# MLP rows normed on ScalarE, gate parts turned an iteration later, and more buffers under the weighed rows and the blur

## The chip, the cores and the metric

The kernel runs on one core of a Trainium2 chip. The metric is the device time of one execution in microseconds, the median of 3 runs.

## The reference, cut to what matters

```python
# each image: 64 pixels x 32 channels; in the first block 16 tokens x 128 features
x = x + L0_conv(ln_c(x))                 # embedding, attention, then this MLP:
    hn2 = _ln(h, n2_g, n2_b)
    h = h + gelu(hn2 @ w1 + b1) @ w2 + b2
t = to_tokens(x)
    p = softmax(ln(t) @ router_w + router_b); top_p, top_i = top_k(p, 2); top_p /= sum(top_p)
    expert_out = einsum("bnd,edc->bnec", ln(t), expert_w) + expert_b
t = t + sum_k top_p[k] * expert_out[top_i[k]]
x = x + blur5x5(ln_c(x))                 # one 5x5 kernel for all channels
t = t + recurrence(ln(t))                # batch-normed projection, then 64 steps of a sigmoid recurrence
```

## The kernel before

The program has three phases, each a block with one instruction stream for each engine: attention, rows (the MLP, the experts and the blur), recurrence. The change lies in the rows phase. The 512 images lie as 8 pairs of groups (`PAIR = 8`), each 128 partitions x 1024 elements of f32, and stay on the chip. A loop of 19 iterations is a software pipeline: in iteration i, `stages(i)` gives the pair at each stage. The MLP (`a`) runs in iterations 0 to 7, the norm before the router (`f`) one iteration behind, the choice of the two experts (`g`) two behind; from iteration 8 the experts (`m`), their addition and norm (`n`), the blur (`b`) and the last norm (`c`) follow. Each engine works its stream strictly in the order written, and semaphores hold an instruction until its operands are there, so the place of a call in the loop decides whose wait holds up what. Each of the 8 experts of a pair takes a `gate` (TensorE spreads the gates into banks 4 and 5), a `weigh` (VectorE multiplies them with the rows) and a `share` (TensorE multiplies the weighed rows with the expert's weights).

Of the kernel before, what the change touches and what calls it, by code (L numbers as in the profile page):

```python
# [20 lines left out]
T = 4  # L21
# [682 lines left out]
def rows_phase(core, w, d, blur, select, ident16, banks, XA, H2, XN3T, stats):  # L704
# [6 lines left out]
                  " u_bn u_aggr u_var rsq u_normed u_turned uT_kept up_done gelu_done down_done u_summed u_res x1_done"  # L711
# [6 lines left out]
    with ExitStack() as tmp:  # L718
# [7 lines left out]
        var, rs, tmp_p, tmp_t = (sb(n, NV) for n in ("var", "rs", "tmp_p", "tmp_t"))  # L726
# [7 lines left out]
        mT, x2a, xb, yb = hn, hnT, res, mid  # L734
# [25 lines left out]
        def stages(i):  # L760
            return [p if 0 <= p < PAIR else None for p in (i, i - 1, i - 2, i - PAIR, i - PAIR - 1, i - PAIR - 2, i - PAIR - 3)]

        with nc.Block() as block:
# [6 lines left out]
            def _(pe):  # L770
# [31 lines left out]
                def turn_e(p):  # L802

                    if p:
                        pe.wait_ge(s["choose"], (p - 1) * CHOOSE + 2)
                        pe.wait_ge(s["parts_kept"], p)
                    for l in range(2):
                        pe.wait_ge(s["e_normed"], 2 * p + l + 1)
                        for t in range(T):
                            at = l * W + t * P  # L810
                            mm = pe.transpose(bank(6 + l)[:, t * P:t * P + P], xe[:, at:at + P], ident)
                    mm.then_inc(s["e_turned"], 1)

                def route(p):
                    pe.wait_ge(s["e_kept"], p + 1)
                    if p == 0:
                        pe.wait_ge(s["mix_set"], 1)
                    for k in range(2 * T):
                        at = p * N2 + k * P
                        mm = pe.matmul(bank(6)[:, k * 32:k * 32 + 32], XA[:, at:at + P], w["mix"][:, E * C:E * C + 32],  # L820
                                       start=True, stop=True)
                    mm.then_inc(s["routed"], 1)

                def turn_parts(p):
                    pe.wait_ge(s["parts"], p + 1)
                    pe.wait_ge(s["e_kept"], p + 1)
                    if p == 0:
                        pe.wait_ge(s["ident_cast"], 1)
                    if p == PAIR - 1:
                        pe.wait_ge(s["x2a_done"], 2)  # L830
# [15 lines left out]
                def share(p, e):  # L846
# [9 lines left out]
                    for t in range(T):  # L856
                        for j in range(PPT):
                            r = slice(32 * j, 32 * j + 32)
                            src = yb[r, (e % 2) * N2:(e % 2) * N2 + N2].rearrange("p (l t n) -> p l t n", l=2, t=T)[:, :, t, :]
# [4 lines left out]
                def turn_m(p, c):  # L864
# [4 lines left out]
                    if p == 1:  # L869
                        pe.wait_ge(s["parts_kept"], PAIR)  # L870
# [8 lines left out]
                def blur_rows(p, last):  # L879
# [11 lines left out]
                    for j in range(PPT):  # L891
                        for k in range(4):
                            r = slice(32 * k, 32 * k + 32)
                            src = x2a[r, :].rearrange("p (l j n) -> p l j n", l=2, j=PPT)[:, :, j, :]
# [34 lines left out]
                pe.matmul(bank(5)[:, 0:288], w["block"][:, :], w["mix"][:, :], start=True, stop=True).then_inc(s["mix_summed"], 1)  # L929
# [3 lines left out]
                for i in range(2 * PAIR + 3):  # L933
                    a, f, g, m, n, b, c = stages(i)
# [24 lines left out]
                    if m is not None:  # L959
                        share(m, 0)  # L960
                        gate(m, 2)
                        share(m, 1)
                        gate(m, 3)
                    if b is not None:
                        turn_x2(b, n, c)
                    if m is not None:
                        share(m, 2)
# [3 lines left out]
                    if a is None and g is not None:  # L971
                        turn_parts(g)
# [4 lines left out]
                    if m is not None:  # L977
                        share(m, 4)
# [10 lines left out]
            def _(act):  # L989
                def gelu(g):  # L990
                    q, k = g // 4, g % 4
                    act.wait_ge(s["up_done"], g + 1)
                    if g >= 4:
                        act.wait_ge(s["down_done"], g - 3)
                    act.activation(mid[:, (g % 4) * W:(g % 4) * W + W], bank(1 + g % 3), ACT.Gelu,  # L995
                                   bias=w["b1"][:, k:k + 1]).then_inc(s["gelu_done"], 1)

# [67 lines left out]
                act.activation(blur[:, :], blur[:, :], ACT.Exp, scale=scale2[:, :]).then_inc(s["dist_exp"], 1)  # L1065
                load_table(act, "gelu")
                keep_uT(0)
                gelu(0)
                gelu(1)
                for i in range(2 * PAIR + 3):  # L1070
                    a, f, g, m, n, b, c = stages(i)
                    if a is not None:
                        keep_uT(2 * a + 1)
                        for k in range(8):
                            if k == 1 and f is not None:
                                square("e", xe, sqe, f)
                            if k == 4 and a + 1 < PAIR:
                                keep_uT(2 * a + 2)
                            if k == 5 and g is not None:
                                half_tanh(g)  # L1080
                            if k == 7 and g is not None:
                                keep_parts(g)
                            if 8 * a + k + 2 < STEPS:
                                gelu(8 * a + k + 2)
                        if f is not None:
                            keep_xT(f)
# [16 lines left out]
                    if a is None and g is not None:  # L1103
                        keep_parts(g)
# [12 lines left out]
            def _(pool):  # L1117
# [8 lines left out]
                def scale_e(p):  # L1126
                    pool.wait_ge(s["rsq"], RSQRT_STEPS * (p + 3))
                    pool.wait_ge(s["e_squared"], p + 1)
                    for l in range(2):
                        rstd = rs[:, 2 * T + l * G:2 * T + (l + 1) * G]  # L1130
# [29 lines left out]
                def center_b(p):  # L1160
# [3 lines left out]
                    for l in range(2):  # L1164
                        mean = small["b"]["mean"][:, l * G:(l + 1) * G]
                        pool.tensor_tensor(groups(half(xb, l)), groups(half(x2a, l)), widen(mean, 2, C), ALU.subtract)\
# [24 lines left out]
                for i in range(2 * PAIR + 3):  # L1191
                    a, f, g, m, n, b, c = stages(i)
# [6 lines left out]
                    if g is not None:  # L1199
                        split(g)  # L1200
# [4 lines left out]
                    if b is not None:  # L1205
                        center_r(b)
                    if n is not None:
# [5 lines left out]
            def _(dve):  # L1213
                def stats_u(p):

                    at = lambda k: p * N2 + k * D
                    for k in range(2 * T):
# [10 lines left out]
                def rsqrt_of(lo, hi, n):  # L1228
                    rsqrt(dve, rs[:, lo:hi], var[:, lo:hi], tmp_p[:, lo:hi], tmp_t[:, lo:hi], s["rsq"], n)

                def norm_u(q):
                    dve.wait_ge(s["rsq"], RSQRT_STEPS * (q // 2 + 1))
                    if q >= 2:
                        dve.wait_ge(s["u_turned"], q - 1)
                    for t in range(T):
                        k = (q % 2) * T + t
                        last = dve.tensor_scalar(hn[:, k * D:k * D + D], H2[:, q * W + t * D:q * W + t * D + D],  # L1237
                                                 mv[:, 2 * k:2 * k + 1], rs[:, k:k + 1], ALU.subtract, ALU.mult)
                    last.then_inc(s["u_normed"], 1)
# [78 lines left out]
                def weigh(p, e):  # L1318
                    if p == 0 and e == 0:
                        dve.wait_ge(s["down_done"], STEPS)  # L1320
                    if E * p + e >= 2:
                        dve.wait_ge(s["shared"], E * p + e - 1)
                    for l in range(2):
                        dve.wait_ge(s[f"spread{l}"], E * p + e + 1)
                        at = (e % 2) * N2 + l * W
                        dve.tensor_tensor(yb[:, at:at + W], bank(4 + l), XA[:, p * N2 + l * W:p * N2 + l * W + W], ALU.mult)\  # L1326
                           .then_inc(s[f"weighed{l}"], 1)

                def add_experts(p):

                    if p:
                        dve.wait_ge(s["blurred"], p)
                    for l in range(2):
                        dve.wait_ge(s["mo_turned"], 2 * p + l + 1)
                        dve.tensor_tensor(half(x2a, l).rearrange("p (j t c) -> p j t c", j=PPT, t=T),
# [32 lines left out]
                rsqrt_of(0, 2 * T, 0)  # L1368
                norm_u(0)
                norm_u(1)  # L1370
# [4 lines left out]
                dve.scalar_tensor_tensor(out=w["mix"][:, :], in0=bank(5)[:, 0:288], scalar=-1.0 / C, in1=w["mix"][:, :],  # L1375
# [9 lines left out]
                for i in range(2 * PAIR + 3):  # L1385
                    a, f, g, m, n, b, c = stages(i)
# [6 lines left out]
                    ahead = a is not None and a + 1 < PAIR  # L1393
                    if ahead:
                        stats_u(a + 1)
                    if g is not None:
                        choose_first(g)
                    if f is not None:
                        variance_e(f)
                    if ahead or f is not None:  # L1400
                        lo, hi = 0 if ahead else 2 * T, NV if f is not None else 2 * T
                        if ahead:
                            dve.wait_ge(s["u_var"], a + 2)
                        rsqrt_of(lo, hi, i + 1)
# [17 lines left out]
                    if g is not None:  # L1422
                        weights(g)
                    if n is not None:
                        variance("b", sqb, 1e-6, n)
                    if m is not None:
                        weigh(m, 4)
                    if n is not None:
# [11 lines left out]
                    if ahead:  # L1440
                        norm_u(2 * a + 3)
                    if a == PAIR - 1:
                        add_mlp(2 * a + 1)
# [224 lines left out]
```

## Time and profile before

| | before |
|---|---|
| median of 3 runs (lowest, highest) | 871.33 us (869.22, 872.4) |
| the profiled execution's time / its span | 864.82 us / 863.0 us |
| busy over the span: TensorE / VectorE / ScalarE / GpSimd | 609.1 / 567.5 / 307.4 / 238.1 us |
| granted TensorE clock, mean | 0.855 of full speed |
| MLP part of the rows phase: first to last `down` matmul (L798) | 339.5 to 542.0 us |
| 441 to 466 us (one stretch of the MLP part): TensorE / VectorE / ScalarE / GpSimd busy, clock | 17.79 / 17.18 / 8.93 / 8.22 of 25 us, 0.98 |
| 650 to 675 us (one stretch of the expert part): the same | 17.57 / 18.81 / 9.50 / 8.21 of 25 us, 0.93 |
| recurrence, 760 to 863 us: the same | 82.85 / 37.46 / 52.16 / 12.65 of 103 us, 0.86 |
| a norm of the MLP rows on VectorE (L1237), 128x128, x64 | 32.9 us, 575 ns each |
| ScalarE, 128x64 x128 (L1517) / 128x256 x32 (L410) / 128x512 x64 (L995) | 310 / 560 / 687 ns each |

An engine's busy time is what it worked, and its waits are told by the instruction that ended them. The engines of the rows phase are all idle for part of each iteration, so the order of events in one iteration says more than the busy shares.

### The profile page before, as it was taken

To read this page: it belongs to the slowest core of one execution; us is meant where nothing else is said; L and a number is where in the kernel's file an instruction comes from. 1 tells how busy PE (TensorE), PEld (TensorE's weight loads), DVE (VectorE), ACT (ScalarE), POOL (GpSimd) and SP (SyncE) were. 2 spreads that over 40 slices of the span, in tenths; PEclk is the share of its full clock that TensorE was granted. 3 is DMA by queue.
4 is the path that set the end of the run, shared out by engine and by line. 5 is a ranking of instruction groups with operands and counts; after the bars stand their busy time and mean duration, and the time that the engine had idled before them with its cause. 6 is when DMAs were issued, how large, how long until landed. Compare 5 with 4: busy or idle time off the path is not lost. (4 is left out here: it accounts for less than half of the span.)

```text
span 863.0 us, 16397 instructions
## 1 busy us (share of the span) xinstructions
PE 609.1 (71%) x6325; PEld 425.5 (49%) x6365; DVE 567.5 (66%) x1655; ACT 307.4 (36%) x673; POOL 238.1 (28%) x237
## 2 busy tenths in 40 slices
PE   3377696866957755796787677674667677665998
PEld 3265574654746543564565556331333343342786
DVE  3787877888688347656876666756777767741343
ACT  2143252542434322332343333112223433444455
POOL 0323223232232302323434435202233323331000
PEclk9696997988889586989999989666899989986998
DMA  6200000000000010000000000000000000000111
GB/s 230 99 2 1 1 0 0 0 0 0 0 0 2 1 38 1 0 1 1 0 1 1 1 0 1 2 1 2 2 2 2 3 2 2 2 2 0 50 74 74
DMA packets 2799, 12.91 MB, mean 15 GB/s; under 512 B 305, under 2 KB 561, under 8 KB 2097
## 3 DMA queue, kind: packets, MB, share of 16 engines
q1 hardware_dynamic: 2736, 12.06, 3.7%
q8 instruction: 42, 0.69, 0.3%
q14 instruction: 21, 0.16, 0.1%
HBM read 7.86 MB, written 4.19 MB: 14 GB/s over the span
## 5 line engine op out<-in xcount | busy, mean ns | idle before, releaser
L1326 DVE TENSOR_TENSOR f_mid<-banks,XA 128x512 f32<-128x512 f32 x128 | 82.1, 683 | 28.6 <-remote 22.7
L798 PEld LDWEIGHTS banks<-pack,f_mid 128*128 128x128 f32 x512 | 73.0, 206 | 33.9 <-issue 33.4
L238 PE MATMUL banks<-pack,a_xc 128*128 128x128 f32 x128 | 27.1, 363 | 77.7 <-DVE a_xc L541 64.6
L788 PE MATMUL banks<-f_hnT,pack 128*128 128x512 f32 x128 | 74.6, 670 | 0.9 <-ACT f_hnT L1002 0.9
L843 PE MATMUL banks<-f_pT,select 128*128 128x512 bf16 x89 | 38.4, 457 | 49.4 <-DVE f_mid L1326 44.1
L798 PE MATMUL banks<-pack,f_mid 128*128 128x128 f32 x512 | 72.6, 289 | 0.0
L995 ACT ACTIVATE f_mid<-banks,pack 128x512 f32<-128x512 f32 x64 | 43.8, 687 | 75.2 <-PE banks L788 74.1
L238 PEld LDWEIGHTS banks<-pack,a_xc 128*128 128x128 f32 x128 | 19.4, 184 | 82.4 <-DVE a_xc L541 69.4
L860 PE MATMUL banks<-f_mid,pack 32*32 32x256 f32 x2048 | 52.7, 445 | 6.6 <-DVE f_mid L1326 5.8
L1244 DVE TENSOR_TENSOR H<-banks,f_res 128x512 f32<-128x512 f32 x16 | 11.0, 687 | 63.6 <-PE banks L798 63.6
L843 PEld LDWEIGHTS banks<-f_pT,select 128*128 128x128 bf16 x128 | 10.1, 102 | 80.8 <-DVE f_mid L1326 67.7
L1550 DVE TENSOR_TENSOR H<-XA,Y 128x128 f32<-128x128 f32 x64 | 23.8, 373 | 37.5 <-ACT Y L1517 37.5
L410 ACT ACTIVATE a_xnT<-banks,pack 128x256 f32<-128x256 f32 x32 | 16.3, 560 | 86.6 <-PE banks L238 86.6
L1517 ACT ACTIVATE Y<-banks,r_bias 128x64 f32<-128x64 f32 x128 | 33.3, 310 | 26.9 <-PE banks L1500 26.1
L1492 PE MATMUL banks<-XN3T,r_wxsT 128*128 128x128 f32 (+1 forms) x124 | 40.1, 413 | 0.0
L1500 PE MATMUL banks<-Y,pack 128*128 128x64 f32 x256 | 39.4, 277 | 0.8 <-ACT Y L1517 0.7
L1500 PEld LDWEIGHTS banks<-Y,pack 128*128 128x128 f32 x256 | 34.0, 193 | 10.9 <-ACT Y L1517 10.2
L1123 POOL TENSOR_TENSOR f_xe<-H,f_emean 128x512 f32<-128x512 f32 x16 | 16.4, 1048 | 75.7 <-DVE f_emean L1252 75.7
L779 PE MATMUL banks<-pack,f_hn 128*128 128x128 f32 x64 | 12.8, 335 | 32.9 <-DVE f_hn L1237 32.9
L493 POOL TENSOR_TENSOR a_hr<-a_hv,a_half 128x8 f32<-128x8 f32 x8 | 13.1, 1636 | 77.5 <-DVE a_hv L164 77.5
L1237 DVE TENSOR_SCALAR f_hn<-H,f_mv,f_rs 128x128 f32<-128x128 f32 x64 | 32.9, 575 | 0.3
L255 PE MATMUL banks<-a_xnT,pack 128*128 128x256 f32 x128 | 32.9, 411 | 0.0
(227 smaller groups left out, 1470.4 us busy)
## 6 DMA issues: line engine op xcount, KB each, us to landing
XA<-in_x SPq DMA_DIRECT2D x4, 1024.0 KB, 4.9
out<-H SPq DMA_DIRECT2D x7, 512.0 KB, 2.6
pack<-in_pack SPq DMA_DIRECT2D x1, 1547.5 KB, 6.5
pack<-in_pack SPq DMA_DIRECT2D x1, 626.0 KB, 5.0
pack<-in_pack SPq DMA_DIRECT2D x1, 579.0 KB, 3.8
f_select<-in_select SPq DMA_DIRECT2D x1, 512.0 KB, 4.2
out<-H SPq DMA_DIRECT2D x1, 384.0 KB, 2.3
f_dist<-in_dist SPq DMA_DIRECT2D x1, 256.0 KB, 2.8
```

Of the source, the lines that this page charges most:

```text
L238: mm = pe.transpose(dst[:, t * P:t * P + P], src[:, t * P:t * P + P], ident)
L255: mm = pe.matmul(dst[:, :, :, odd], w["pew"][:, (2 * odd + dy) * D:(2 * odd + dy + 1) * D], src[:, :, dy, :], start=(dy == 0), stop=(dy == 1))
L788: pe.matmul(bank(1 + g % 3), w["w1"][:, k * P:k * P + P], half(hnT, q % 2), start=True, stop=True)\
L798: mm = pe.matmul(bank(4 + q % 2)[:, t * D:t * D + D], mid[:, at:at + P], w["w2"][:, k * D:k * D + D], start=(k == 0 and t == 0), stop=(k = ...
L843: pe.matmul(bank(4 + l), select[:, e * P:e * P + P], pT[:, p * N2 + l * W:p * N2 + l * W + W], start=True, stop=True).then_inc(s[f"spread{ ...
L860: mm = pe.matmul(bank(j)[32 * t:32 * t + 32, 0:256], w["mix"][r, e * C:e * C + C], src, start=(e == 0), stop=(e == E - 1), skip_group_chec ...
L995: act.activation(mid[:, (g % 4) * W:(g % 4) * W + W], bank(1 + g % 3), ACT.Gelu, bias=w["b1"][:, k:k + 1]).then_inc(s["gelu_done"], 1)
L1237: last = dve.tensor_scalar(hn[:, k * D:k * D + D], H2[:, q * W + t * D:q * W + t * D + D], mv[:, 2 * k:2 * k + 1], rs[:, k:k + 1], ALU.sub ...
L1326: dve.tensor_tensor(yb[:, at:at + W], bank(4 + l), XA[:, p * N2 + l * W:p * N2 + l * W + W], ALU.mult)\
L1492: pe.matmul(slots(h, n, count), wxsT[:, :], steps(XN3T)[:, n // PPT, n % PPT:n % PPT + count, h * 32:h * 32 + 32, :], start=(n % GR == 0), ...
L1500: pe.matmul(slots(h, n, 1), w["vT"][:, :], Y[:, (n - 1) % YS, h * HALF:h * HALF + HALF], start=False, stop=True, skip_group_check=True).th ...
L1517: act.activation(Y[:, n % YS, h * HALF:h * HALF + HALF], slots(h, n, 1), ACT.Sigmoid, bias=bias[:, 0:1]).then_inc(s[f"y_done{h}"], 1)
```

## The change

The norm of the MLP rows leaves VectorE: ScalarE computes `rs * x + shift`, with `shift = -mean * rs` from one small VectorE instruction. The statistics of a pair (`stats_u`, `root`) are taken two iterations ahead instead of one, so `rs` and `shift` have two halves. The turn of the gate parts gets a stage of its own (`h`, three behind `a`), and `route` moves ahead of the last `down`. Three buffers hold weighed rows instead of two, and two hold the rows under the blur instead of one; `add_experts` moves up on VectorE, `gate(m, 1)` goes ahead of the blur on TensorE.

```diff
-            return [p if 0 <= p < PAIR else None for p in (i, i - 1, i - 2, i - PAIR, i - PAIR - 1, i - PAIR - 2, i - PAIR - 3)]
+            return [p if 0 <= p < PAIR else None for p in (i, i - 1, i - 2, i - 3, i - PAIR, i - PAIR - 1, i - PAIR - 2, i - PAIR - 3)]
...
-        mT, x2a, xb, yb = hn, hnT, res, mid
+        mT, xb = hn, res
+        ring, rows2 = (mid[:, 0:N2], mid[:, N2:2 * N2], sqe[:, :]), (hnT[:, :], xe[:, :])
...
 @block.tensor
                     if a is not None:
                         turn_u(2 * a + 1)
                         for k in range(8):
                             if k == 4 and a + 1 < PAIR:
                                 turn_u(2 * a + 2)
-                            if k == 6 and g is not None:
-                                turn_parts(g)
-                            if k == 7 and f is not None:
+                            if k == 1 and h is not None:
+                                turn_parts(h)
+                            if k == 6 and f is not None:
                                 turn_e(f)
                             if 8 * a + k + 2 < STEPS:
                                 up(8 * a + k + 2)
+                            if k == 7 and f is not None:
+                                route(f)
                             down(8 * a + k)
-                        if f is not None:
-                            route(f)
                     if m is not None:
                         gate(m, 0)
                     if n is not None:
                         turn_m(n, c)
+                    if m is not None:
+                        gate(m, 1)
                     if b is not None:
                         blur_rows(b, min(b + 2, PAIR))
                     if m is not None:
-                        gate(m, 1)
+                        gate(m, 2)
                     if c is not None:
                         turn_r(c, n)
                     if m is not None:
                         share(m, 0)
-                        gate(m, 2)
                         share(m, 1)
                         gate(m, 3)
+                        share(m, 2)
                     if b is not None:
                         turn_x2(b, n, c)
...
 @block.scalar
+                def norm_u(q):
+                    p = q // 2
+                    act.wait_ge(s["u_shift"], p + 1)
+                    if q >= 2:
+                        act.wait_ge(s["u_turned"], q - 1)
+                    for t in range(T):
+                        k = (q % 2) * T + t
+                        at = (p % 2) * NV + k
+                        last = act.activation(hn[:, k * D:k * D + D], H2[:, q * W + t * D:q * W + t * D + D], ACT.Identity,
+                                              scale=rs[:, at:at + 1], bias=shift[:, (p % 2) * 2 * T + k:(p % 2) * 2 * T + k + 1])
+                    last.then_inc(s["u_normed"], 1)
...
                         for k in range(8):
+                            if k == 4 and a + 1 < PAIR:
+                                keep_uT(2 * a + 2)
+                            if 8 * a + k + 2 < STEPS:
+                                gelu(8 * a + k + 2)
+                            if k == 0 and a + 1 < PAIR:
+                                norm_u(2 * a + 2)
+                            if k == 1 and h is not None:
+                                keep_parts(h)
+                            if k == 2 and f is not None:
                                 square("e", xe, sqe, f)
                             if k == 4 and a + 1 < PAIR:
+                                norm_u(2 * a + 3)
+                            if k == 6 and f is not None:
+                                keep_xT(f)
...
 @block.gpsimd: split(g) goes behind residual(2 * a + 1), center_b and center_r
...
 @block.vector
                 def weigh(p, e):
-                    if E * p + e >= 2:
-                        dve.wait_ge(s["shared"], E * p + e - 1)
+                    if E * p + e >= 3:
+                        dve.wait_ge(s["shared"], E * p + e - 2)
...
                 def add_experts(p):
-                    if p:
-                        dve.wait_ge(s["blurred"], p)
+                    if p >= 2:
+                        dve.wait_ge(s["blurred"], p - 1)
...
                     if f is not None:
-                        if f < PAIR - 1:
-                            add_mlp(2 * f + 1)
+                        add_mlp(2 * f + 1)
                         total_e(f)
                     if m is not None:
                         weigh(m, 0)
-                    ahead = a is not None and a + 1 < PAIR
-                    if ahead:
-                        stats_u(a + 1)
                     if g is not None:
                         choose_first(g)
+                    ahead = i + 2 < PAIR
+                    if ahead:
+                        stats_u(i + 2)
+                    if n is not None:
+                        add_experts(n)
+                    if m is not None:
+                        weigh(m, 1)
                     if f is not None:
                         variance_e(f)
...
                     if n is not None:
-                        add_experts(n)
-                        total("b", x2a[:, :], n)
+                        total("b", rows2[n % 2], n)
+                    if m is not None:
+                        weigh(m, 2)
                     if b is not None:
                         dve.wait_ge(s["x2_kept"], b + 1)
                         total("r", x2[:, :], b)
-                    if m is not None:
-                        weigh(m, 1)
-                        weigh(m, 2)
-                    if ahead:
-                        norm_u(2 * a + 2)
...
-                    if ahead:
-                        norm_u(2 * a + 3)
```

## Rows read from the trace of the kernel before

**Rows 1.** Waits from 270 to 560 us; columns: total us, times, longest.
```profile
PE banks L779 <- DVE f_hn L1237: 32.9, 7, 8.0
...
PE banks L832 <- POOL f_parts L1158: 14.6, 6, 4.1
```

**Rows 2.** Timeline of an MLP iteration: start, duration in us, engine, line, work, [idle before].
```profile
435.85 0.69 DVE L1244 TENSOR_TENSOR H<-banks,f_res 128x512 f32<-128x512 f32 x1 [6.93 <-PE banks L798]
...
447.49 2.69 DVE L1237 TENSOR_SCALAR f_hn<-H,f_mv,f_rs 128x128 f32<-128x128 f32 x4
447.53 2.05 POOL L1131 TENSOR_TENSOR f_xe<-f_xe,f_rs 128x512 f32<-128x512 f32 x2 [4.99 <-DVE f_rs L108]
```

**Rows 3.** Timeline of an expert iteration, where the blur stands.
```profile
653.61 1.29 DVE L1326 TENSOR_TENSOR f_mid<-banks,XA 128x512 f32<-128x512 f32 x2 [1.30 <-remote]
654.42 0.86 PEld L876 LDWEIGHTS banks<-pack,f_hn 128*128 128x128 f32 x8 [1.20 <-ACT f_hn L1037]
...
658.29 1.29 DVE L1335 TENSOR_TENSOR f_hnT<-banks,H 128x512 f32<-128x512 f32 x2 [3.39 <-PE banks L895]
```

More of the change, by code:

```diff
@@ L725, in rows_phase @@
         NV = 2 * T + G2
-        var, rs, tmp_p, tmp_t = (sb(n, NV) for n in ("var", "rs", "tmp_p", "tmp_t"))
+        var, tmp_p, tmp_t = (sb(n, NV) for n in ("var", "tmp_p", "tmp_t"))
+        rs, shift = sb("rs", 2 * NV), sb("shift", 4 * T)
         es1, emean = sb("es1", G2), sb("emean", G2)
@@ L805, in turn_e @@
                         pe.wait_ge(s["choose"], (p - 1) * CHOOSE + 2)
-                        pe.wait_ge(s["parts_kept"], p)
+                    if p >= 2:
+                        pe.wait_ge(s["parts_kept"], p - 1)
+                    if p == 0:
+                        pe.wait_ge(s["mix_set"], 1)
                     for l in range(2):
@@ L825, in turn_parts @@
                     pe.wait_ge(s["parts"], p + 1)
-                    pe.wait_ge(s["e_kept"], p + 1)
+                    pe.wait_ge(s["e_kept"], min(p + 2, PAIR))
                     if p == 0:
                         pe.wait_ge(s["ident_cast"], 1)
+                    if p >= PAIR - 2:
+                        pe.wait_ge(s["x2a_done"], 2 * (p - PAIR + 3))
                     if p == PAIR - 1:
-                        pe.wait_ge(s["x2a_done"], 2)
+                        pe.wait_ge(s["x2T_kept"], 1)
                     for k in range(2 * T):
@@ L868, in turn_m @@
                         pe.wait_ge(s["choose"], (PAIR - 1) * CHOOSE + 2)
-                    if p == 1:
-                        pe.wait_ge(s["parts_kept"], PAIR)
+                    if p <= 2:
+                        pe.wait_ge(s["parts_kept"], PAIR - 2 + p)
                     if c:
@@ L928, in _ @@
                 pe.wait_ge(s["dist_clamped"], 1)
-                pe.matmul(bank(5)[:, 0:288], w["block"][:, :], w["mix"][:, :], start=True, stop=True).then_inc(s["mix_summed"], 1)
+                pe.matmul(bank(7)[:, 0:288], w["block"][:, :], w["mix"][:, :], start=True, stop=True).then_inc(s["mix_summed"], 1)
                 turn_u(0)
@@ L933, in _ @@
                 for i in range(2 * PAIR + 3):
-                    a, f, g, m, n, b, c = stages(i)
+                    a, f, g, h, m, n, b, c = stages(i)
                     if a is not None:
@@ L966, in _ @@
                     if m is not None:
-                        share(m, 2)
                         gate(m, 4)
@@ L970, in _ @@
                         gate(m, 5)
-                    if a is None and g is not None:
-                        turn_parts(g)
+                        share(m, 4)
+                    if a is None and h is not None:
+                        turn_parts(h)
                     if a is None and f is not None:
@@ L1065, in _ @@
                 act.activation(blur[:, :], blur[:, :], ACT.Exp, scale=scale2[:, :]).then_inc(s["dist_exp"], 1)
+                norm_u(0)
                 load_table(act, "gelu")
+                norm_u(1)
                 keep_uT(0)
@@ L1070, in _ @@
                 for i in range(2 * PAIR + 3):
-                    a, f, g, m, n, b, c = stages(i)
+                    a, f, g, h, m, n, b, c = stages(i)
                     if a is not None:
@@ L1074, in _ @@
                         for k in range(8):
-                            if k == 1 and f is not None:
+                            if k == 4 and a + 1 < PAIR:
[7 more added lines that the diff above has]
+                            if k == 2 and f is not None:
                                 square("e", xe, sqe, f)
                             if k == 4 and a + 1 < PAIR:
-                                keep_uT(2 * a + 2)
-                            if k == 5 and g is not None:
+                                norm_u(2 * a + 3)
+                            if k == 6 and f is not None:
+                                keep_xT(f)
+                            if k == 7 and g is not None:
                                 half_tanh(g)
[L1081 to L1086, printed above, removed]
                     if a is None and f is not None:
@@ L1102, in _ @@
                         guess("b", n)
-                    if a is None and g is not None:
-                        keep_parts(g)
+                    if a is None and h is not None:
+                        keep_parts(h)
                     if b is not None:
@@ L1126, in scale_e @@
                 def scale_e(p):
-                    pool.wait_ge(s["rsq"], RSQRT_STEPS * (p + 3))
+                    pool.wait_ge(s["rsq"], RSQRT_STEPS * (p + 4))
                     pool.wait_ge(s["e_squared"], p + 1)
                     for l in range(2):
-                        rstd = rs[:, 2 * T + l * G:2 * T + (l + 1) * G]
+                        at = ((p + 3) % 2) * NV + 2 * T + l * G
+                        rstd = rs[:, at:at + G]
                         pool.tensor_tensor(groups(half(xe, l)), groups(half(xe, l)), widen(rstd, 2, C), ALU.mult)\
@@ L1165, in center_b @@
                         mean = small["b"]["mean"][:, l * G:(l + 1) * G]
-                        pool.tensor_tensor(groups(half(xb, l)), groups(half(x2a, l)), widen(mean, 2, C), ALU.subtract)\
+                        pool.tensor_tensor(groups(half(xb, l)), groups(half(rows2[p % 2], l)), widen(mean, 2, C), ALU.subtract)\
                             .then_inc(s["b_centered"], 1)
@@ L1191, in _ @@
                 for i in range(2 * PAIR + 3):
-                    a, f, g, m, n, b, c = stages(i)
+                    a, f, g, h, m, n, b, c = stages(i)
                     if f is not None:
@@ L1206, in _ @@
                         center_r(b)
+                    if g is not None:
+                        split(g)
                     if n is not None:
@@ L1216, in stats_u @@
                     at = lambda k: p * N2 + k * D
+                    if p:
+                        dve.wait_ge(s["u_shift"], p)
                     for k in range(2 * T):
@@ L1226, in stats_u, with root @@
                                       1e-5, None, ALU.add).then_inc(s["u_var"], 1)
[L1228 to L1239, printed above, removed]
+                def root(lo, hi, n):
+                    at = (n % 2) * NV
+                    if n >= 2 and lo == 0:
+                        dve.wait_ge(s["u_normed"], 2 * n - 2)
+                    if n >= 5:
+                        dve.wait_ge(s["e_normed"], 2 * (n - 4))
+                    rsqrt(dve, rs[:, at + lo:at + hi], var[:, lo:hi], tmp_p[:, lo:hi], tmp_t[:, lo:hi], s["rsq"], n)
+                    if lo == 0:
+                        dve.wait_ge(s["rsq"], RSQRT_STEPS * (n + 1))
+                        at2 = (n % 2) * 2 * T
+                        dve.scalar_tensor_tensor(out=shift[:, at2:at2 + 2 * T], in0=mv[:, :].rearrange("p (t k) -> p t k", k=2)[:, :, 0],
+                                                 scalar=-1.0, in1=rs[:, at:at + 2 * T], op0=ALU.mult, op1=ALU.mult)\
+                           .then_inc(s["u_shift"], 1)
                 def add_mlp(q):
@@ L1320, in weigh @@
                         dve.wait_ge(s["down_done"], STEPS)
-                    if E * p + e >= 2:
-                        dve.wait_ge(s["shared"], E * p + e - 1)
+                    if E * p + e >= 3:
+                        dve.wait_ge(s["shared"], E * p + e - 2)
                     for l in range(2):
                         dve.wait_ge(s[f"spread{l}"], E * p + e + 1)
-                        at = (e % 2) * N2 + l * W
-                        dve.tensor_tensor(yb[:, at:at + W], bank(4 + l), XA[:, p * N2 + l * W:p * N2 + l * W + W], ALU.mult)\
+                        dve.tensor_tensor(half(ring[(E * p + e) % 3], l), bank(4 + l), XA[:, p * N2 + l * W:p * N2 + l * W + W], ALU.mult)\
                            .then_inc(s[f"weighed{l}"], 1)
                 def add_experts(p):
-                    if p:
-                        dve.wait_ge(s["blurred"], p)
+                    if p >= 2:
+                        dve.wait_ge(s["blurred"], p - 1)
                     for l in range(2):
                         dve.wait_ge(s["mo_turned"], 2 * p + l + 1)
-                        dve.tensor_tensor(half(x2a, l).rearrange("p (j t c) -> p j t c", j=PPT, t=T),
+                        dve.tensor_tensor(half(rows2[p % 2], l).rearrange("p (j t c) -> p j t c", j=PPT, t=T),
                                           bank(6 + l).rearrange("p (j t c) -> p j t c", j=PPT, t=T),
@@ L1367, in _ @@
                 dve.wait_ge(s["u_var"], 1)
-                rsqrt_of(0, 2 * T, 0)
-                norm_u(0)
-                norm_u(1)
+                root(0, 2 * T, 0)
+                stats_u(1)
+                dve.wait_ge(s["u_var"], 2)
+                root(0, 2 * T, 1)
                 dve.wait_ge(s["mix_summed"], 1)
@@ L1400, in _ @@
                     if ahead or f is not None:
-                        lo, hi = 0 if ahead else 2 * T, NV if f is not None else 2 * T
                         if ahead:
-                            dve.wait_ge(s["u_var"], a + 2)
-                        rsqrt_of(lo, hi, i + 1)
+                            dve.wait_ge(s["u_var"], i + 3)
+                        root(0 if ahead else 2 * T, NV if f is not None else 2 * T, i + 2)
                     if n is not None:
-                        add_experts(n)
-                        total("b", x2a[:, :], n)
+                        total("b", rows2[n % 2], n)
+                    if m is not None:
+                        weigh(m, 2)
                     if b is not None:
@@ L1427, in _ @@
                         weigh(m, 4)
+                    if g is not None:
+                        weights(g)
                     if n is not None:
@@ L1439, in _ @@
                         weigh(m, 7)
-                    if ahead:
-                        norm_u(2 * a + 3)
-                    if a == PAIR - 1:
-                        add_mlp(2 * a + 1)
 def recurrence_phase(core, w, d, select, banks, X2T, XN3T, stats, H2, out):
```

17 lines of the change are left out of this document (5 added, 12 removed).

## The prediction

> No single engine bounds the rows phase: in either part TensorE and VectorE are busy about 18 of 25 us, and the length of an iteration is set by where their ordered streams wait for each other.
>
> In the MLP part TensorE waits 32.9 us for rows normed by VectorE and 14.6 us for the gate parts [rows 1]. The norm that it waits for starts at 447.49, only after the statistics and roots [rows 2]. With ScalarE norming a pair ahead and the parts an iteration later, both waits, 47.5 us, leave the path. ScalarE takes on 64 instructions, which I estimate at 0.4 us each between its 128x64 and 128x256 rows, some 3 us an iteration of which it works 9 in 25; that fits. But the router's norm stays inside the iteration: from `add_mlp` at 435.85 to the scaled rows at 449.58 it takes 13.7 us [rows 2], VectorE's statistics still stand in it, and TensorE will now ask for it a step earlier. I expect this chain to take back about half, leaving 3.5 us gained in each of 7 iterations: 24.5 us.
>
> In the expert part VectorE sits idle 3.39 us before `add_experts`, since the single buffer must first be blurred, though the rows were turned about 2.8 us earlier (654.42 plus 1.1) [rows 3]. Two buffers and the earlier gate fill this wait. VectorE's own 18.8 of 25 us and TensorE's ordered gates keep some of it: I take 2 us in each of 7 iterations, 14 us. The start, with a second pair's statistics and norms on ScalarE ahead of the first turn, may cost 2 us.
>
> Sum: 871.3 - 24.5 - 14 + 2 = 834.8 us, so about 835.
>
> The strongest way to the other side: ScalarE's bursts of four norms hold GELUs back on TensorE's path, 1.6 us twice in each of 7 iterations (22 us), and the router's chain gives back the whole 47.5 us while the blur's gain goes to the gates: 871 + 22 = 893 us at worst, more likely near 880.
>
> I predict 835 us, with 815 to 860 holding it 8 times in 10; chances 0.90 faster by over 0.5%, 0.05 within 0.5%, 0.05 slower.

## The result and the profile after

The changed kernel took 785.75 us (median of 4 runs, 776.42 to 788.67) against 870.28 us (869.0 to 872.4) for the kernel before: ratio 0.8991, 95% interval 0.891 to 0.9072, so about 85 us faster. That is outside the predicted range of 815 to 860 us.

The profiled execution, the fastest of the four, took 776.42 us and spans 774.6 us, 88.4 us less than before. Two stretches hold 88.0 us of it:

| | before | after | difference |
|---|---|---|---|
| start to the first `down` weight load | 339.5 us | 340.4 us | +0.9 us |
| MLP part: first to last `down` weight load | 339.5 to 542.0: 202.5 us | 340.4 to 488.7: 148.3 us | -54.2 us |
| expert part: first weight load of `gate` to the last of `share` | 544.3 to 752.4: 208.1 us | 490.0 to 664.3: 174.3 us | -33.8 us |
| from there to the end | 110.6 us | 110.3 us | -0.3 us |

The step from the MLP part to the expert part, not in the table, fell from 2.3 to 1.3 us.

The busy times changed much less: TensorE 609.1 to 592.9 us, VectorE 567.5 to 542.2, ScalarE 307.4 to 331.0. What went is waiting, and with it half-speed matmuls: in the MLP part TensorE's busy time fell from 153.9 to 141.8 us, so 12.1 of the 54.2 us are matmuls that ran faster and 42.1 are idle time. The stages by window show one full MLP iteration, from one `add_mlp` of the odd group to the next. Before (columns: stretch, length, busy us and count of TensorE, its weight loads, VectorE, ScalarE, GpSimd, then granted clock, DMA share, GB/s):

```profile
435.85:463.55 27.70, 20.48 (x120) 15.41 (x120) 19.82 (x59) 9.95 (x15) 10.91 (x12) 0.94 0.00 1
```

After, the same stretch of the loop and then one iteration of the expert part:

```profile
412.87:432.40 19.53, 18.66 (x122) 14.14 (x121) 17.30 (x52) 12.90 (x22) 11.68 (x13) 1.00 0.00 1
606.04:626.23 20.19, 17.34 (x367) 8.61 (x365) 17.51 (x33) 9.22 (x18) 8.24 (x8) 1.00 0.01 3
```

The MLP iteration went from 27.70 to 19.53 us; TensorE is now busy for 18.66 of them, at the full granted clock. ScalarE is busy for 12.90 us, 3 more than before.

The waits from 366 us on, which leave out the first iteration, are the answer to [rows 1]. Before, from 366 to 541 us, TensorE waited 39.6 us for normed rows and for the gate parts, 6.6 us in each of 6 iterations:

```profile
PE banks L779 <- DVE f_hn L1237: 25.0, 6, 6.7
PE banks L832 <- POOL f_parts L1158: 14.6, 6, 4.1
```

After, from 366 to 489 us, both lines are gone; what TensorE waits for is the router's normed rows, 6.3 us in total:

```profile
PE banks L816 <- POOL f_xe L1157: 6.3, 14, 0.9
PE banks L823 <- ACT XA L1033: 0.2, 1, 0.2
```

The timeline of the same iteration answers to [rows 2]: the last addition at 412.87, the roots done at 423.77 (L108), the scaled rows from 423.85, and TensorE turning the first half at 425.04 after a wait of 0.40 us:

```profile
423.57 0.20 DVE L108 SCALAR_TENSOR_TENSOR f_rs<-f_tmp_p,f_rs 128x40 f32<-128x40 f32 x1
...
423.85 2.24 POOL L1157 TENSOR_TENSOR f_xe<-f_xe,f_rs 128x512 f32<-128x512 f32 x2 [3.93 <-DVE f_rs L108]
423.89 1.29 DVE L1319 SCALAR_TENSOR_TENSOR f_lg<-f_sel,f_d 128x256 f32<-128x256 f32 x1
...
425.04 0.63 PE L816 MATMUL banks<-pack,f_xe 128*128 128x128 f32 x4 [0.40 <-POOL f_xe L1157]
...
432.40 0.69 DVE L1274 TENSOR_TENSOR H<-banks,f_res 128x512 f32<-128x512 f32 x1 [0.59 <-PE banks L800]
```

In the expert part, the lines that answer to [rows 3]: the experts' addition (L1364) now waits 0.29 us, not 3.39, and runs beside the blur (L894, L900) instead of behind it; the next spread (L848) is ahead of the blur.

```profile
604.47 1.29 DVE L1355 TENSOR_TENSOR f_mid<-banks,XA 128x512 f32<-128x512 f32 x2 [1.30 <-PE banks L848]
605.28 1.09 PE L881 MATMUL banks<-pack,f_hn 128*128 128x128 f32 x8 [0.70 <-ACT f_hn L1056]
606.04 1.29 DVE L1364 TENSOR_TENSOR f_hnT<-banks,H 128x512 f32<-128x512 f32 x2 [0.29 <-PE banks L881]
606.21 0.59 PE L848 MATMUL banks<-f_pT,select 128*128 128x512 bf16 x2
606.74 2.01 PE L894 MATMUL banks<-f_res,blur 32*128 32x256 f32 x32
607.37 1.29 DVE L1355 TENSOR_TENSOR f_sqe<-banks,XA 128x512 f32<-128x512 f32 x2
```

The attention phase, which the change does not touch, took some 10 us longer in two of the experiments' profiled executions (the MLP part began at 349.1 and 350.0 us, at a granted clock of 0.76 and 0.78 from 20 to 310 us) than in all the others (338.5 to 340.7 us, at 0.83), so the parts are compared by their own lengths in the traces and a difference of 10 us between two totals alone is not read as an effect.

The parts' own lengths repeat well where nothing in them was changed: the MLP part took 148.3, 147.8 and 147.9 us in three kernels with the same MLP code, the expert part 174.3, 176.4 and 176.7 us in three with the same expert code.

### The profile page after: what moved, and what is told of

It reads as the page before. It is cut to its first block and busy times, and to the rows that moved or that the text cites. A ratio compares the mean times of both kernels' runs of the same rounds, so it can differ in the third digit from the quotient of the medians.

```text
span 774.6 us, 16462 instructions
## 1 busy us (share of the span) xinstructions
PE 592.9 (77%) x6365; PEld 411.5 (53%) x6365; DVE 542.2 (70%) x1610; ACT 331.0 (43%) x737; POOL 242.8 (31%) x237
## 5 line engine op out<-in xcount | busy, mean ns | idle before, releaser
L800 PEld LDWEIGHTS banks<-pack,f_mid 128*128 128x128 f32 x512 | 66.8, 192 | 27.3 <-issue 26.4
L790 PE MATMUL banks<-f_hnT,pack 128*128 128x512 f32 x128 | 68.4, 619 | 2.5 <-ACT f_hnT L1021 2.5
L800 PE MATMUL banks<-pack,f_mid 128*128 128x128 f32 x512 | 68.1, 276 | 0.0
L1355 DVE TENSOR_TENSOR f_mid<-banks,XA 128x512 f32<-128x512 f32 x86 | 55.3, 684 | 12.4 <-PE banks L848 11.5
L848 PE MATMUL banks<-f_pT,select 128*128 128x512 bf16 x128 | 45.8, 413 | 22.5 <-DVE f_mid L1355 15.4
L865 PE MATMUL banks<-f_mid,pack 32*32 32x256 f32 x1376 | 34.2, 413 | 7.6 <-DVE f_mid L1355 6.8
L848 PEld LDWEIGHTS banks<-f_pT,select 128*128 128x128 bf16 x128 | 10.9, 99 | 53.6 <-DVE f_mid L1355 29.2
L617 DVE TENSOR_TENSOR a_vblk<-banks,pack 128x512 f32<-128x512 f32 x32 | 22.1, 692 | 13.9 <-PE banks L299 10.7
L1355 DVE TENSOR_TENSOR f_sqe<-banks,XA 128x512 f32<-128x512 f32 x42 | 27.0, 684 | 5.4 <-PE banks L848 5.1
L1013 ACT ACTIVATE f_hn<-H,f_shift,f_rs 128x128 f32<-128x128 f32 x64 | 26.2, 481 | 7.6 <-DVE f_shift L1267 7.6
```

The source lines that it names most:

```text
L790: pe.matmul(bank(1 + g % 3), w["w1"][:, k * P:k * P + P], half(hnT, q % 2), start=True, stop=True)\
L800: mm = pe.matmul(bank(4 + q % 2)[:, t * D:t * D + D], mid[:, at:at + P], w["w2"][:, k * D:k * D + D], start=(k == 0 and t == 0), stop=(k = ...
L848: pe.matmul(bank(4 + l), select[:, e * P:e * P + P], pT[:, p * N2 + l * W:p * N2 + l * W + W], start=True, stop=True).then_inc(s[f"spread{ ...
L865: mm = pe.matmul(bank(j)[32 * t:32 * t + 32, 0:256], w["mix"][r, e * C:e * C + C], src, start=(e == 0), stop=(e == E - 1), skip_group_chec ...
L1013: last = act.activation(hn[:, k * D:k * D + D], H2[:, q * W + t * D:q * W + t * D + D], ACT.Identity, scale=rs[:, at:at + 1], bias=shift[: ...
L1355: dve.tensor_tensor(half(ring[(E * p + e) % 3], l), bank(4 + l), XA[:, p * N2 + l * W:p * N2 + l * W + W], ALU.mult)\
```

## The experiments

The runs with the norm on VectorE, the statistics one ahead, the parts' order alone and one buffer under the blur were made on one chip, with the kernel before at 863.31 us there; the other two on another (863.95 us). The changed kernel's own runs above had the kernel before at 870.28 us beside them, so a total from here can be set beside 785.75 us only roughly. Theory 1: the MLP part was held by dependency chains that ran through one iteration, one over the rows' norm and one over the gate parts. Theory 2: it was VectorE's load.

**The norm back on VectorE, statistics still two ahead** (shortened)

```diff
 @block.scalar
-    norm_u(2 * a + 2) at step 0, norm_u(2 * a + 3) at step 4
 @block.vector
+                    if a is not None and a + 1 < PAIR:
+                        norm_u(2 * a + 2)        # just ahead of variance_e
                     if f is not None:
                         variance_e(f)
...
+                    if a is not None and a + 1 < PAIR:
+                        norm_u(2 * a + 3)        # at the end of the iteration
```

> The changed kernel, with the norm of the MLP rows back on VectorE; its statistics still come two iterations ahead. The first norm of a pair stands just before the router's variance on VectorE, the second at the end of the iteration. Theory 1 (the gain of the MLP part comes from taking the rows' norm off the router's chain, and from taking the gate parts out of the iteration; the engine hardly matters): the router's chain, which sets the 19.5 us of an iteration, grows by one norm of four instructions, 1.4 us, so about 21 us an iteration, the MLP part 10 to 14 us longer than its 148.6 us and the kernel about 795 to 800 us. Theory 2 (it is VectorE's load that counted): the 4 us of norms come back in each iteration, and the wait of TensorE for the normed rows with them; the MLP part is 35 us or more longer and the kernel at 820 us or above.

Measured: 797.64 us (median of 4; three between 797.47 and 798.83, one 785.2). The trace is of the execution of 797.47 us, 12 us above the fastest of the same kernel, so its lengths are not taken as the price of the edit. What can be compared is the two fastest executions, 785.2 us here and 776.42 us of the changed kernel: 9 us, near the 10 to 14 expected. In the trace the MLP part ran from 339.2 to 508.6 us, 169.4 us, 21.1 us more than after the change; the expert part hardly differs (176.4 us). An iteration took 23.9 us, at a granted clock of 0.86:

```profile
418.95:442.85 23.90, 21.79 (x120) 16.25 (x120) 20.12 (x60) 9.94 (x14) 11.71 (x12) 0.86 0.00 1
```

and its timeline shows where the norm stands:

```profile
441.05 1.88 DVE L1261 TENSOR_SCALAR f_hn<-H,f_rs,f_shift 128x128 f32<-128x128 f32 x4
...
442.85 0.68 DVE L1269 TENSOR_TENSOR H<-banks,f_res 128x512 f32<-128x512 f32 x1
...
443.08 1.09 PE L781 MATMUL banks<-pack,f_hn 128*128 128x128 f32 x4 [1.46 <-DVE f_hn L1261]
```

The second norm stands ahead of the addition in VectorE's order, so both the addition, which starts the router's chain, and TensorE's turn wait for it. VectorE was busy for 20.12 of the 23.9 us. By either number, 9 or 21.1 us, less than half of the 54.2 us comes back, and not the 35 us or more of theory 2: theory 1 holds for the larger share. How much of the 21.1 us is the norm's place and how much the lower clock of this execution is open.

**Statistics one ahead, the norm on ScalarE**

```diff
-                    ahead = i + 2 < PAIR
+                    ahead = i + 1 < PAIR
                     if ahead:
-                        stats_u(i + 2)
+                        stats_u(i + 1)
...
-                        root(0 if ahead else 2 * T, NV if f is not None else 2 * T, i + 2)
+                        root(0 if ahead else 2 * T, NV if f is not None else 2 * T, i + 1)
 @block.scalar
-                            if k == 0 and a + 1 < PAIR:
+                            if k == 3 and a + 1 < PAIR:
                                 norm_u(2 * a + 2)
```

> The changed kernel, with the statistics and roots of a pair taken one iteration ahead as before, in the same roots as the router's norm; ScalarE still norms the rows, but can do the first half only once those roots are there, at step 3 of the iteration. Theory 1 (coupling): TensorE at step 4 (7.6 us after the last addition of the MLP) needs rows whose roots come 10.9 us after it, plus 1.6 us of norm: a wait of about 5 us in each of 6 full iterations, and a lower granted clock behind it. An iteration of about 24.5 to 26 us, the MLP part 30 to 40 us longer, the kernel about 815 to 825 us. Theory 2 (engine): nearly nothing comes back, under 8 us, the kernel at 795 us or below.

Measured: 812.44 us (811.57 to 821.9), ratio to before 0.9356 (0.9272 to 0.944). In the trace, which is of the execution of 821.9 us, the MLP part took 185.6 us (349.1 to 534.7), 37.3 us more than after the change; iterations of 25.0 and 26.1 us. TensorE's wait is where theory 1 put it:

```profile
452.26 1.65 ACT L1013 ACTIVATE f_hn<-H,f_shift,f_rs 128x128 f32<-128x128 f32 x4 [3.46 <-DVE f_shift L1267]
...
454.06 1.09 PE L781 MATMUL banks<-pack,f_hn 128*128 128x128 f32 x4 [5.09 <-ACT f_hn L1013]
...
454.93 1.92 PE L790 MATMUL banks<-f_hnT,pack 128*128 128x512 f32 x2
```

Moving the norm to another engine without taking its statistics out of the router's roots leaves most of the time lost. The pair of matmuls behind the wait took 1.92 us instead of 1.02.

**The order around the gate parts as before**

```diff
-                            if k == 1 and h is not None:
-                                turn_parts(h)
-                            if k == 6 and f is not None:
+                            if k == 6 and g is not None:
+                                turn_parts(g)
+                            if k == 7 and f is not None:
                                 turn_e(f)
                             if 8 * a + k + 2 < STEPS:
                                 up(8 * a + k + 2)
-                            if k == 7 and f is not None:
-                                route(f)
                             down(8 * a + k)
+                        if f is not None:
+                            route(f)
```

with `keep_parts`, `half_tanh`, `keep_xT`, `split` and `weights` at their old places as well.

> The changed kernel, with the order around the gate parts as before: turned in the iteration in which they are computed, at step 6, the router's turn at step 7, the route behind the last down matmuls, split and weights at their old places. Theory 1 (a second chain through the iteration): from the addition over the router's roots (10.9 us), the second choice, the weights and the split to the parts is some 20 us, and behind it stand two steps, the turn and the route, 7 to 8 us; so an iteration of 26 to 28 us although the rows are normed ahead, the MLP part 35 to 50 us longer and the kernel about 820 to 835 us. Rival (the parts cost only the wait of 2 to 2.6 us an iteration that the waits of before list): an iteration of about 22 us, the MLP part 12 to 18 us longer, the kernel near 800 us.

Measured: 842.47 us (838.43 to 848.47), ratio to before 0.9729 (0.9626 to 0.9832). The MLP part took 208.4 us (338.5 to 546.9), 60.1 us more than after the change and even more than before it, in iterations of 30.65 us. TensorE waited 7.40 us for the parts in the iteration looked at, where before the change the waits looked at were 2.00 and 2.90. The interval reaches from a gain over the kernel before of 1.7% to one of 3.7%, so that the gain is more than 2% isn't shown. Part of this came from something else in the edit: the router's square on ScalarE had kept its new place behind the GELU of step 2, and with TensorE late and at half clock it ran 9.8 us after the addition:

```profile
439.62 1.05 ACT L1025 ACTIVATE f_sqe<-f_xe 128x1024 f32<-128x1024 f32 x1
...
440.69 1.22 DVE L1284 TENSOR_REDUCE f_es<-f_sqe 128x32 f32<-128x1024 f32 x1 [2.44 <-ACT f_sqe L1025]
```

So the run was made again with the square at its old place too.

**The same, with the square ahead of step 1's GELU**

```diff
+                            if k == 1 and f is not None:
+                                square("e", xe, sqe, f)
...
-                            if k == 2 and f is not None:
-                                square("e", xe, sqe, f)
```

> The changed kernel with the order around the gate parts as before, and this time the router's square on ScalarE back at its old place too (ahead of the GELU of step 1, not behind that of step 2); the norm of the rows is still ScalarE's and its statistics two ahead. So this is the MLP part with the norm's change alone. With the parts' order alone put back the square came 9.8 us after the addition instead of 5.8, and an iteration took 30.65 us. Theory 1 (two chains of nearly one length; the one through the parts runs over VectorE's order and is only 1 or 2 us shorter than the iteration of before): roots 11.5 us after the addition, 6.0 to the gates, 2.4 to the parts, 6.2 to 7.6 behind them, so 26 to 27.5 us an iteration, the MLP part 192 to 203 us and the kernel some 45 us above the changed one, 820 to 835 us: the norm's change alone gains next to nothing. Rival (the parts are worth their listed wait): with the square back an iteration takes 22 us and the kernel is near 800 us.

Measured: 839.08 us (829.24 to 839.35), ratio to before 0.9693 (0.9625 to 0.9761). The MLP part took 194.0 us (340.7 to 534.7): 45.7 us more than after the change, 8.5 less than before it; the expert part, whose first iterations also turn parts, 180.5 us, 6.2 more. An iteration took 28.1 us, no less than before. The waits from 366 to 535 us:

```profile
PE banks L835 <- POOL f_parts L1182: 31.7, 6, 6.5
PE banks L823 <- ACT XA L1031: 4.8, 6, 0.8
```

and the chain in the timeline, from one addition to the next:

```profile
427.64 0.69 DVE L1272 TENSOR_TENSOR H<-banks,f_res 128x512 f32<-128x512 f32 x1 [10.31 <-PE banks L800]
...
439.57 0.20 DVE L108 SCALAR_TENSOR_TENSOR f_rs<-f_tmp_p,f_rs 128x40 f32<-128x40 f32 x1
...
445.34 0.42 DVE L1344 TENSOR_TENSOR f_gt<-f_sel 128x256 f32<-128x256 f32 x1
...
447.51 0.67 POOL L1182 TENSOR_TENSOR f_parts<-f_rest,f_parts 128x256 bf16<-128x256 f32 x1
...
448.24 1.03 PE L835 MATMUL banks<-ident,f_parts 128*128 128x128 bf16 x8 [6.52 <-POOL f_parts L1182]
449.06 2.02 PE L790 MATMUL banks<-f_hnT,pack 128*128 128x512 f32 x2
...
455.75 0.69 DVE L1272 TENSOR_TENSOR H<-banks,f_res 128x512 f32<-128x512 f32 x1 [9.98 <-PE banks L800]
```

12.1 us to the roots, 6.0 to the gates, 2.4 to the parts, 7.6 to the end of the iteration. The wait for the rows' norm is gone, and the wait for the parts, 14.6 us in the list of before, has grown to 31.7. The rival falls: the parts' listed wait was not what they cost. The edit puts back a group of moves (the turn of the parts, the router's turn, `route`, `split`, `weights`); which of them carries how much of the 45.7 us was not tested.

**One buffer under the blur**

```diff
-rows2 = (hnT[:, :], xe[:, :])
+rows2 = (hnT[:, :], hnT[:, :])
...
-                    if p >= 2:
-                        dve.wait_ge(s["blurred"], p - 1)
+                    if p:
+                        dve.wait_ge(s["blurred"], p)
```

> The changed kernel, with one buffer under the blur instead of two: the experts' addition waits for the blur of the pair before again. Theory 1 (the second buffer carries the gain of the expert part): VectorE's wait of 3.4 us comes back in each of 7 iterations and delays the gates behind it; an iteration of 23.5 to 25 us instead of 20.2, the kernel 22 to 32 us longer, about 808 to 817 us. Rival (the gain comes from the third buffer of weighed rows and from the gate ahead of the blur): the wait is filled by other work, under 10 us come back, the kernel at 795 us or below.

Measured: 810.57 us (800.98 to 812.57), ratio to before 0.9302 (0.9199 to 0.9405). The expert part took 197.3 us (499.0 to 696.3), 23.0 more than after the change, in iterations of 23.5 us. The wait is back, and the next spread behind it:

```profile
607.27 1.29 DVE L1364 TENSOR_TENSOR f_hnT<-banks,H 128x512 f32<-128x512 f32 x2 [3.82 <-PE banks L900]
...
609.93 0.39 PE L848 MATMUL banks<-f_pT,select 128*128 128x512 bf16 x1 [2.83 <-DVE f_mid L1355]
```

Theory 1 holds: taking the second buffer away costs 23.0 of the 33.8 us.

**Two buffers of weighed rows**

```diff
-ring[(E * p + e) % 3]
+ring[(E * p + e) % 2]
...
-                    if E * p + e >= 3:
-                        dve.wait_ge(s["shared"], E * p + e - 2)
+                    if E * p + e >= 2:
+                        dve.wait_ge(s["shared"], E * p + e - 1)
```

> The changed kernel with two buffers of weighed rows instead of three; the blur keeps its two. Theory 1: TensorE's share of the first experts stands behind the blur, so VectorE's third product must wait for the first share, some 1.6 us in each of 7 iterations; the expert part 8 to 14 us longer, the kernel near 796 us. Rival: the third buffer is never needed, and the kernel stays within 3 us of the changed one.

Measured: 786.5 us (783.72 to 788.1), ratio to before 0.9087 (0.9017 to 0.9157). By the totals it can't be told from the changed kernel, but the expert part took 184.4 us (489.1 to 673.5), 10.1 more than after the change. VectorE's waits from 545 to 670 us hold one line that the changed kernel has not, for `share`:

```profile
DVE f_mid L1355 <- PE banks L848: 9.7, 10, 2.0
DVE f_mid L1355 <- PE banks L865: 9.7, 6, 1.7
```

Six waits, one in each full iteration. The 10.1 us are clear of the 2.4 us by which the expert part differs between kernels with the same expert code. 23.0 + 10.1 is 33.1 of the 33.8 us: if the two effects add, which no run with both taken away shows, the two buffers account for nearly the whole gain of the expert part.

## Why the prediction was wrong

The main cause of the measured outcome: in each full MLP iteration of the kernel before, TensorE stood in two chains of nearly one length, both starting at the MLP's last addition. One ran over the router's norm, whose roots were computed together with those of the MLP rows (11.6 us after the addition), to the rows' norm. The other ran on from those roots, over the choice of experts to the gate parts; it did so by VectorE's order and not by data, as the operands of the second choice were ready at 443.7 us and it started at 450.09. The change cut both, and an iteration fell from 27.7 to 19.5 us, 54.2 us over the MLP part. With either one put back alone the gain is mostly gone: with the statistics one iteration ahead as before (norm on ScalarE) an iteration took 25.0 to 26.1 us and the MLP part was 37.3 us longer; with the order around the gate parts as before (norm on ScalarE, statistics two ahead) an iteration took 28.1 us and the part was 45.7 us longer. The expert part gave another 33.8 us.

The prediction was 835 us, a gain of 36.5 us, with a range down to 815; the measured median was 785.75, a gain of 85. Point by point:

- *The two waits of TensorE, 47.5 us in the list of waits, leave the path.* They did, and the direction was right. But the list of waits didn't price them one by one. With the rows normed ahead and only the parts' order put back, the wait for the parts was 31.7 us instead of 14.6, and an iteration still took 28.1 us against 27.7: taking the first wait away alone only let the second grow.
- *The router's norm, 13.7 us inside the iteration, takes back about half of it, leaving 3.5 us in each of 7 iterations, 24.5 us.* This is the step that failed, and the larger part of the miss: 54.2 us came, and the router's chain took back 6.3 us in all, not half of 47.5. The chain still runs through the iteration (10.9 us from the addition to the roots, TensorE's turn at 12.2 us, 7.4 more to the next addition, 19.5 us), but TensorE comes to it just then: it waited 0.40 us there in the iteration looked at, and was busy for 18.66 of the 19.5 us, so its own work nearly fills the iteration. The share taken back was a guess; it set the length of the chain against the wait, and not against TensorE's own work up to that turn.
- *The length of an iteration.* The sum started from stretches of 25 us, the average over all eight. The first two iterations, which lack the later stages, and the last were shorter (the last 22.8 us); a full one took 27.7 to 28.4 us from one addition to the next, and it is those that the change shortens, each by 8 to 9 us.
- *Not in the sum at all: TensorE's clock.* Behind its longest waits TensorE ran at half speed. In the kernel before, the pair of matmuls ahead of a GELU took 1.91 us behind each of four waits of 4.3 us or more for normed rows, and 1.02 us behind the two waits of 2.7 us:

```profile
421.94 1.08 PE L779 MATMUL banks<-pack,f_hn 128*128 128x128 f32 x4 [4.32 <-DVE f_hn L1237]
422.82 1.91 PE L788 MATMUL banks<-f_hnT,pack 128*128 128x512 f32 x2
...
450.32 0.63 PE L779 MATMUL banks<-pack,f_hn 128*128 128x128 f32 x4 [2.66 <-DVE f_hn L1237]
450.78 1.02 PE L788 MATMUL banks<-f_hnT,pack 128*128 128x512 f32 x2
```

  A long wait is not needed for it: twice (at 438.82 and 466.87 us) the pair took 1.90 and 1.92 us behind the 16 small matmuls of the router. After the change the granted clock is 1.00 in every stretch of the MLP part from 358 us on, where before it was 0.84 to 0.98, and the same 128 and 512 matmuls of the MLP have 136.5 us of busy time instead of 147.2. The Trainium skill, "TensorE: Matmul & The Clock Gate", section "What's actually happening", says that the throttled clock is the default and activity releases it. The rows agree in that the pair takes 1.02 us again (the level of 2.4 GHz) within a few matmuls of TensorE working on after the 1.91 us (the level of 1.2 GHz).
- *ScalarE takes the norms at 0.4 us each.* Right: 1.63 us for four in the timeline, 0.48 us each by the profile's mean. The feared delay of GELUs did not come: the matmuls behind them waited 1.0 us for them in the whole part.
- *Expert part: the wait of 3.39 us ahead of the experts' addition is filled, worth 2 us in each of 7 iterations, 14 us.* The mechanism was right and its size too small by more than half: 33.8 us, a full iteration from 24.8 to 20.2 us. With one buffer under the blur the whole wait came back (3.82 us) and an iteration took 3.3 us more, 23.0 us in all; VectorE's other work hid little of it. The third buffer of weighed rows had no term of its own; with two buffers of them, VectorE waited 1.6 us in each iteration for the experts' matmuls, and the part was 10.1 us longer.
- *The start costs 2 us.* The MLP part began 0.9 us later, which is inside the 2.2 us by which its begin differs between the kernels of the experiments (338.5 to 340.7 us), so no cost can be told.

Did the change of engine matter? With the norm back on VectorE and the statistics still two ahead, the fastest of four runs was 9 us above the fastest of the changed kernel (785.2 and 776.42 us, on two chips). In the one trace, of a run 12 us above that fastest, the MLP part was 21.1 us longer. So the engine bears less than half of the MLP part's gain by either number. The Trainium skill, "Perfetto Trace Analysis", section "Optimizing Scalar/DVE Operations", says that offloading to ScalarE may make sense when VectorE is saturated; here VectorE was 72% busy before (19.8 of 27.7 us), and the offload still paid. Why is read from that trace and not tested: the norm stands ahead of the addition in VectorE's order, so what starts at the addition waits for it.

Left open: of the 54.2 us, 12.1 are TensorE's busy time and 42.1 its idle time, but no run holds the clock while a wait goes, so what the waits alone are worth isn't shown. Which of the moves around the gate parts carries that chain's share wasn't tested. The early spread ahead of the blur wasn't undone by itself; the two buffers leave it 0.7 us, if effects add, which is less than the 2.4 us by which the part's length differs between kernels with the same code there.

## What to carry to other kernels

In a software pipeline of several engines, find the cycle, not the waits: follow one full iteration from a repeated instruction to its next occurrence, and write down each chain that runs through it with its length. Waits of one engine that follow each other in an iteration are no separate prices: taking the first away may only lengthen the second (14.6 to 31.7 us here), and taking both away can give more than their sum: 6.6 us of listed waits in an iteration went, and 8.2 us came, 1.8 of them as TensorE's busy time at the higher clock. When a value is needed in mid-iteration and rests on nothing that the iteration computes, take it an iteration ahead; undoing that cost 37.3 us here, and undoing the move to the other engine 9 to 21.

## What the runs showed of the hardware

Work of VectorE beside GpSimd stretches, and moving one instruction moves the stretch to another. Four norms took 2.69 us beside GpSimd's scaling of the router's rows (447.49 us in the trace before) and 1.88 us a little later, beside four shorter instructions of GpSimd. With the norm back on VectorE there is a place where GpSimd stood idle (426.04 us): four norms took 1.11 us there, and 1.88 us at 441.05 us, beside GpSimd again. With the norms gone from VectorE, it is the choice of experts that meets GpSimd: its first instruction took 1.29 us (at 423.89 us in the trace after) where the same instruction took 0.41 us before, and the six together took 5.1 us (423.89 to 429.0) instead of 2.7 (421.72 to 424.4). So 2.4 of the 4.6 us that VectorE had been relieved of were spent again. The Trainium skill, "SBUF — State Buffer", section "SBUF: two separate sides", describes the port pair that the two engines share as an "exclusive lock". The rows agree: GpSimd's first instruction started at 423.85 us and ended near 425.0 (an estimate, half of the 2.24 us of the two); VectorE's, started at 423.89, ended at 425.18.
